# Layer 0's routing rows spread by two transfers per half-unit in place of one

**Profile.** The page is one execution under the profiler, slowest core; times in us unless marked ns, Lnnn a source line. Parts: engine busy times, 40 slices in busy tenths (PEclk is TensorE's granted clock), DMA queues, the critical chain, the costliest instruction groups (busy, mean ns, idle before and its releaser), DMA issues.

```text
span 1177.0 us, 24416 instructions
## 1 busy us (share of the span) xinstructions
PE 980.1 (83%) x9702; PEld 637.3 (54%) x9702; DVE 685.9 (58%) x1428; ACT 529.9 (45%) x1152; POOL 270.8 (23%) x272
## 2 busy tenths in 40 slices
PE   5798999999999856764856766698999999998898
PEld 2255666666666544542543433255666665565686
DVE  7868676776775434421342332767577878762744
ACT  4045556656656512111312111045577777676443
POOL 3402012112111022221232322101023321321454
PEclk9588999999999987666897765557699999999999
DMA  7803142243031022223243343102144133311676
GB/s 194 194 2 82 22 103 59 52 97 86 18 77 49 19 78 91 83 81 117 89 119 102 101 117 112 31 2 61 39 102 96 47 76 92 78 49 46 170 201 155
DMA packets 47709, 99.73 MB, mean 85 GB/s; under 512 B 7494, under 2 KB 38419, under 8 KB 47596
## 3 DMA queue, kind: packets, MB, share of 16 engines
q1 hardware_dynamic: 47596, 98.18, 32.1%
HBM read 58.17 MB, written 0.65 MB: 50 GB/s over the span
## 4 chain that ended last, share of the span: by engine, by line
PE 30%; DMA 7%; issue 4%; DVE 3%; ACT 3%; SPq 2%; POOL 2%; POOLq 0%; DVEq 0%; ACTq 0%
PE ps L1405 10%; PE po L1426 7%; DMA wb<-routing 6%; PE pm L1371 3%; ACT probs L1049 2%; DVE mx_part L498 2%; PE ps L1611 2%; DMA wts<-in_experts 2%; PE po L1640 1%; PE pm L1611 1%; PE pc L1331 1%; PE pc L1344 1%; SPq L1760 1%; PE pm L1640 1%; POOL oraw L961 1%
## 5 line engine op out<-in xcount | busy, mean ns | idle before, releaser
L1049 ACT ACTIVATE probs<-ps 121x400 f32<-121x400 f32 (+1 forms) x768 | 356.7, 503 | 218.3 <-PE ps L1409 124.8
L1405 PE MATMUL ps<-qst,kst 128*121 128x400 f32 (+3 forms) x768 | 322.7, 466 | 26.9 <-ACT probs L1049 26.1
L498 DVE TENSOR_REDUCE mx_part<-pm 100x2 f32<-100x964 f32 x184 | 204.6, 1158 | 79.0 <-PE pm L1371 78.9
L1405 PEld LDWEIGHTS ps<-qst,kst 128*121 128x121 f32 (+3 forms) x768 | 143.4, 191 | 146.2 <-ACT probs L1049 90.3
L1426 PE MATMUL po<-probs,vaug 121*32 121x100 f32 x6144 | 180.7, 261 | 1.5 <-ACT probs L1049 1.5
L501 DVE CUSTOM_DVE_ANT_0 junk<-pm,negq 100x964 bf16<-100x964 f32 x128 | 143.6, 1158 | 52.0 <-PE pm L1371 51.6
L1426 PEld LDWEIGHTS po<-probs,vaug 121*32 121x32 f32 x6144 | 136.3, 114 | 55.2 <-ACT probs L1049 32.4
L648 DVE TENSOR_TENSOR w_lo<-wts,w_hi 128x256 fp32r<-128x256 f32 x110 | 52.9, 481 | 193.8 <-ACT w_hi L1128 193.5
L1128 ACT CAST w_hi<-wts 128x256 fp32r<-128x256 f32 x110 | 44.2, 402 | 232.8 <-DMA wts<-in_experts 232.7
L1371 PE MATMUL pm<-khi,qbd 32*100 32x482 f32 x752 | 128.6, 494 | 18.8 <-DVE mx_part L501 9.2
L1611 PE MATMUL ps<-qsel,w_hi 128*128 128x400 f32 x220 | 120.2, 546 | 11.3 <-DVE w_lo L648 11.3
(11 more groups left out here) (241 smaller groups left out, 1104.4 us busy)
## 6 DMA issues: line engine op xcount, KB each, us to landing
kst<-khi SPq DMA_DIRECT2D x128, 180.5 KB, 4.0
wts<-in_experts SPq DMA_DIRECT2D x110, 192.0 KB, 8.7
wb<-routing SPq DMA_DIRECT2D x98, 200.0 KB, 4.1
ctxT<-in_ctxT SPq DMA_DIRECT2D x16, 722.0 KB, 4.6
kst<-klo SPq DMA_DIRECT2D x64, 180.5 KB, 3.9
kst<-kst SPq DMA_DIRECT2D x7, 180.5 KB, 3.8
wb<-routing SPq DMA_DIRECT2D x8, 150.0 KB, 3.6
qsel<-qhi SPq DMA_DIRECT2D x8, 100.0 KB, 2.3
```

Of the source, the lines that this page charges most:

```text
L498: ins = nc.vector.tensor_reduce(parts[:, 2 * i:2 * i + 2, j, x], bank, AX, ALU.max)
L1049: nc.scalar.activation(probs[t % 2][0:r, g * GQ:(g + 1) * GQ], ps[0:r, n % 2, 0:GQ], ACT.Exp, scale=SCALE).then_inc(s["probs_ready"], 1)
L1405: mm = nc.tensor.matmul(ps[0:r, n % 2, 0:GQ], kst[b % 2][0:rows, g, t * KEY_TILE:t * KEY_TILE + r], qst[b % 2][0:rows, g * GQ:(g + 1) * GQ ...
```

**Timings so far.**

| | before |
|---|---|
| median of 3 runs | 1177.86 us (1174.97 to 1178.06) |
| the profiled execution's own time | 1178.84 us |
| its span | 1177.0 us |
| mean granted TensorE clock | 0.863 |
| TensorE busy | 980.1 us, 83% |
| VectorE busy | 685.9 us, 58% |
| ScalarE busy | 529.9 us, 45% |
| GpSimd busy | 270.8 us, 23% |
| first and last start of L961 in layer 0 | 408.6 and 738.6 us |

**Reference program.**

```python
# T = 800 tokens, E = 64 experts, H = 128, F = 64; xn = layernorm(x)
topk_idx, topk_w = route(xn, gate_weight, e_bias)             # 8 of 64 experts for each token
h   = silu(xn @ w1[e].T) * (xn @ w3[e].T)                     # for each expert e
out = sum over e of (h @ w2[e].T) * w[token, e]               # w is topk_w at the chosen experts, else 0
out = out + (silu(xn @ shared_gate.T) * (xn @ shared_up.T)) @ shared_down.T
x   = x + tanh(g_ffn) * out
```

**Change tried.** For layer 0 the spread of a half-unit, one transfer whose source has two outer entries (the rows of two experts), each repeated 64 times, becomes two transfers, each of one row repeated 64 times. The count that GpSimd waits for rises from 16 to 32 for each half-unit of layer 0. Layer 1's spreads are as they were.

```diff
 def spread_landed(l, n):
 
-    return 16 * sum(len(experts_of(k % UNITS1)) if l else 1 for k in range(n % WB_RING, n + 1, WB_RING))
+    return 16 * sum(len(experts_of(k % UNITS1)) if l else 2 for k in range(n % WB_RING, n + 1, WB_RING))
...
                     base, to = v * ROUTE_ROWS[l], wb[n % WB_RING]
                     if l == 0:
-                        sp.dma_start(to[:], scratch[0][base + 2 * u:base + 2 * u + 2, :].unsqueeze(1)
-                                     .broadcast_to([2, 64, HALF])).then_inc(m["wb_in"][n % WB_RING], 16)
+                        for i in range(2):
+                            sp.dma_start(to[64 * i:64 * i + 64, :], scratch[0][base + 2 * u + i:base + 2 * u + i + 1, :]
+                                         .broadcast_to([64, HALF])).then_inc(m["wb_in"][n % WB_RING], 16)
                     else:
```

**Estimate beforehand.** Two loaded DMA engines were taken to bound layer 0's expert stage, then TensorE. The stage shrinks 159 us, less about 10 us of waits: 1178 less 148, about 1030 us, 1000 to 1072 in 8 cases of 10.

**Outcome.** Faster: a run takes 13.3% less time than it did.

| | before | changed |
|---|---|---|
| median | 1176.41 us (1169.05 to 1178.06, 4 runs) | 1019.53 us (1013.73 to 1023.05, 4 runs) |
| ratio to before | | 0.8672, 95% interval 0.8612 to 0.8732 |
| profiled execution: own time, span | 1178.84, 1177.0 us | 1022.14, 1020.3 us |
| mean granted TensorE clock | 0.863 | 0.926 |
| TensorE busy | 980.1 us, 83% | 914.2 us, 90% |

The kernel is 157 us faster. Layer 0's expert stage, from the first to the last start of GpSimd's multiply (L961), shrinks from 330.0 to 179.1 us, which is 150.9 of the 156.7 us between the two spans. Up to 400 us from the start nothing differs (TensorE busy 363.16 and 363.46 us there).

A forecast was written before the change was run, and what follows sets the result against it.

The forecast's parts named there:

- The cause: two engines: Layer 0's expert stage: two DMA engines carry 64 rows each, weight transfers queue behind them, 5.0 us a half-unit.
- The pace after: Layer 0's expert stage after the change: 2.6 us a half-unit as in layer 1, 171 us for 66.
- 10 us of waits: Layer 0's expert stage: about 10 us taken off the saving for second-half routing waits and GpSimd's delayed multiplies.
- Then TensorE sets the pace: Layer 0's expert stage, once the two loaded engines are off the path: TensorE work of 2.42 us a half-unit.
- does not bind: SyncE in layer 0's expert stage: one added issue of about 0.5 us per half-unit, against at least 2.1 us pace.
- 159 less 10: Layer 0's expert stage: shrinks by 159 us, less about 10 us for routing waits and GpSimd's value work.

**Why the prediction was right, and where a step was not.**

**The cause: two engines.** The prediction read the 5.0 us pace of layer 0's expert half-units as two of the 16 DMA engines carrying 64 rows each, with the weight transfers queued behind them. That is shown. Before, DMA activity sat on a floor of about 48 GB/s between the bursts, which two engines at 24 GB/s each give, and weights landed 12.4 us after their issue; with the change they land in 2.9 us. At that rate an engine's 64 rows of 1600 bytes, 102 KB, take 4.3 us (an estimate), most of the 4.6 us between two spreads there. With a single transfer per half-unit whose source has one row repeated 128 times, the kernel took 1009.86 us; with the same two rows as before but the 64-fold repeat as the outer dimension, 1014.91 us, and neither has a floor; with the split into two transfers kept but each source given two outer entries, 1173.54 us, as slow as before; with four outer entries, 1053.43 us and a floor of about 98 GB/s. So the 157 us come from the number of the source's outer entries, not from the number or size of the transfers, nor from what rows they read.

The Trainium skill, "DMA: Bandwidth & Descriptors", section "Why a DMA increments its semaphore by 16 and not by 1", states for transfers issued as here that the number of engines is the largest, up to 16, that divides the outermost dimension longer than one on both sides, and that they are the lowest-numbered ones. By that rule two outer entries get 2 engines, in one transfer or in two, four entries get 4, and the changed kernel, the one row repeated 128 times and the repeat as the outer dimension all get 16. The traces agree: floors of about 48 GB/s for two entries, about 98 for four, and none for the other three. That the engines of successive transfers are the same ones is what the 1173.54 us of two transfers with two entries each show; which numbers they bear, no trace here shows.

**The pace after.** The prediction scaled TensorE's work to layer 1's clock and share of busy time: 2.42 us of work, 2.6 us a half-unit, 171 us for the stage, plus 10 us of waits, 181. Measured: 179.1 us, 2.71 each. That the sum came so close is in part luck, as two of its terms were off and nearly cancelled. TensorE's work was 2.28 us a half-unit (150.73 us over 66), where 2.42 had been forecast. It was smaller although the clock was lower than assumed, 0.94 against 0.98: from 3.2 us at 0.74, scaling by the clock alone would give 2.5 us at 0.94, so it overstated the work, and why is open. The rest of the stage, when TensorE was not busy, was 29 us where the forecast had 21 (11 from layer 1's share and the 10 taken off): it was busy 84% of the stage, not the 93% of layer 1.

**"Then TensorE sets the pace"** held for a part of the stage. How long it took from the first of GpSimd's multiplies by the routing weights (L961) to a later one, in us, tells where the kernels part:

| | to the 26th | to the 41st | to the 56th | to the 66th |
|---|---|---|---|---|
| before | 116.5 | 195.9 | 275.9 | 330.0 |
| changed | 57.9 | 110.0 | 149.7 | 179.1 |
| one transfer of one row | 57.9 | 109.4 | 142.9 | 169.9 |
| changed, all but five spreads left out | 57.9 | 104.1 | 136.1 | 157.4 |

Up to the 26th, spreads and issues cost nothing, so compute set the pace; in 435 to 457 us of the changed kernel that was VectorE, busy 21.24 of 22 us with the second half's routing on top of its own half-units, and TensorE 16.44. Around the second half's routing, between the 26th and the 41st, 5.9 us of the spreads' cost arise. From the 41st on, at 518 us, the changed kernel loses another 15.8 us to the one with all but five spreads left out, and its ScalarE waits for weights 14 times, 26 us in all: there SyncE and the transfers behind it set the pace.

**The step that failed: the added issue "does not bind".** The prediction set 0.5 us more of SyncE per half-unit against a pace of 2.1 us, an average. In the last third of the stage SyncE also issues layer 1's key stacks and queries, and from 511.02 to 583.01 us of the changed kernel its queue has no gap longer than 0.34 us: from the 43rd half-unit on, each spread went out 3.4 to 13.5 us after the multiply that it waits for had ended. Where key stacks are among the issues, 4.24 us lie from one load of weights to the next, six issues, and the chain of work that ended last runs through them. The kernel with one transfer of one row, which lacks the second issue, needs 3.38 us for the like stretch with five issues. Its stage took 169.9 us against 179.1, nearly all of the difference behind the 41st half-unit, and the kernel 1009.86 us against 1019.53. Two rows in one transfer, the repeat outermost, lack it too, with a stage of 172.6 us. The two intervals of the ratio overlap by a hair (0.8571 to 0.8619 and 0.8612 to 0.8732), so the size, about 10 us, is less sure than that the queue is packed there; and whether the issue alone or the second transfer behind it costs it, no run parts. All that remains of the spreads, issues and transfers, costs 22.6 us: with all but five of layer 0's spreads left out the kernel took 996.92 us.

**The sum.** Forecast 1030 us, a saving of 148 (its own terms, 159 less 10, give 149); measured 1019.53, a saving of 157. The stage gives 150.9 us. Another 5.7 us of the spans' difference lie behind the stage (438.4 us left after its last multiply before, 432.7 after). With two transfers of two entries each, which kept the slow stage, 432.2 us were left there, and with one transfer of one row 435.2, so those 5.7 us are not put down to the change; where they come from stays open.

**What to carry to other kernels.**

A broadcast load should have its long dimension outermost in the source: two outer entries of 64 repeats ran on two DMA engines and held a whole stage at 5.0 us a half-unit, while one row repeated 128 times, or 64 repeats of a pair of rows, landed in under 4 us (3.7 and 3.6). The pair with the repeat outermost costs one issue in place of two, but it lays the rows on alternating partitions, so the two experts' features would have to be laid out in turn as well; no kernel here does that. The signs in a profile are a floor of DMA activity that never ends at a small multiple of one engine's rate, an average share far below full, and neighbouring transfers of ordinary shape that land late and whose issue takes microseconds. When an issue is added to a queue, set it against the densest stretch of that queue, not against its average.

**What the runs showed of the hardware.**

- One DMA engine moved about 24 GB/s on rows of 1600 bytes (floors of about 48 and 98 GB/s for two and four engines).
- Two transfers of two outer entries, one after the other, did not take turns over the engines: they shared the same two (a floor of 48 GB/s, and 1173.54 us).
- With two engines always busy, the issue of a transfer over many engines stood still: that of 192 KB of weights took 4.03 us in place of 0.34, though the other engines were idle between the bursts. With four busy, at 440 to 460 us, it took 0.33 to 0.80 us.
- The granted clock of TensorE over this stage was 0.74 when it was busy 192.22 of 300 us, before, and 0.94 when it was busy 150.73 of 180, with the change.
- In the changed kernel the issue of a weight transfer took 0.34 us where SyncE had paused before it (443 us), and 0.58 us where issues followed one another without a pause (529 to 541 us, 567 us).
